# Linear attention and a quantised FFN layer: x tiles ahead of the K and V weights, FFN weights transposed by DMA, Q in super tiles of 256 tokens

**Profiler page.** How to read it: one execution, slowest core, us unless ns; L and a number is a source line. 1 busy time by engine, 2 the same in 40 slices (tenths; PEclk the granted TensorE clock), 3 DMA queues, 4 the chain that set the end, 5 groups by cost and what they waited for, 6 DMA issues and landing times.

```text
span 676.1 us, 10019 instructions; the slowest of 8 cores (671.8 to 676.1 us)
## 1 busy us (share of the span) xinstructions
PE 606.5 (90%) x3008; PEld 281.8 (42%) x3008; DVE 444.1 (66%) x681; ACT 331.6 (49%) x599; POOL 156.7 (23%) x78
## 2 busy tenths in 40 slices
PE   0299999999999999987799999999999999999755
PEld 0144444444444444433344444444444444444321
DVE  3223446656655674452788888888888878888773
ACT  2261333333343333388666566666666666663220
POOL 1000000000000000050244444354444445444230
PEclk9999999999999999989999999999999999999988
DMA  8981348769764443123023464435444353442222
GB/s 187 196 194 30 94 125 187 127 170 189 145 167 124 125 95 94 47 63 125 16 63 128 107 141 94 141 112 131 129 113 140 94 141 97 150 117 90 78 93 78
DMA packets 78915, 80.07 MB, mean 118 GB/s; under 512 B 64144, under 2 KB 64144, under 8 KB 77968
## 3 DMA queue, kind: packets, MB, share of 16 engines
q1 hardware_dynamic: 77568, 71.06, 38.3%
q0 software_dynamic: 1296, 8.39, 8.2%
HBM read 55.57 MB, written 16.78 MB: 107 GB/s over the span
## 4 chain that ended last, share of the span: by engine, by line
PE 74%; DVE 9%; DVEq 4%; DMA 4%; ACT 3%; issue 2%; ACTq 2%; SPq 0%
PE att L278 15%; PE mm L300 14%; PE att L332 14%; PE ffp L342 14%; PE mm L278 13%; DMA xr<-x 4%; DVE y L478 2%; PE kvp L309 2%; DVE am L472 2%; DVEq L545 2%; DVE xdb L480 1%; DVEq L450 1%; ACTq L609 1%; PE ffp L287 1%; PE tr L264 1%
## 5 line engine op out<-in xcount | busy, mean ns | idle before, releaser
L711 POOL TENSOR_TENSOR xr<-xr,kt 128x1024 f32<-128x1024 f32 x32 | 75.7, 2370 | 253.1 <-DVE xdb L480 132.4
L332 PE MATMUL att<-wk_sb,wv_sb 128*128 128x512 bf16 x512 | 121.9, 382 | 9.1 <-DVE xr L541 7.2
L342 PE MATMUL ffp<-wd_sb,ln_tm 128*128 128x512 bf16 x512 | 119.8, 388 | 9.5 <-DVE xr L557 6.2
L300 PE MATMUL mm<-lnT,wq_sb 128*128 128x512 bf16 x512 | 116.0, 379 | 0.0
L278 PE MATMUL mm<-wk_sb,lnT 128*128 128x512 bf16 x480 | 110.4, 383 | 0.0
L278 PE MATMUL att<-wv_sb,lnT 128*128 128x512 bf16 x480 | 109.8, 379 | 0.0
L467 DVE CAST vt<-att 128x512 bf16<-128x512 f32 x60 | 41.5, 691 | 96.7 <-PE att L278 96.7
L715 POOL TENSOR_TENSOR xr<-xr,kt 128x1024 f32<-128x1024 f32 x32 | 75.6, 2363 | 81.1 <-DVE wv_sb L529 57.2
L342 PEld LDWEIGHTS ffp<-wd_sb,ln_tm 128*128 128x128 bf16 x512 | 51.0, 100 | 73.4 <-issue 15.8
L332 PEld LDWEIGHTS att<-wk_sb,wv_sb 128*128 128x128 bf16 x512 | 50.2, 98 | 71.1 <-issue 12.9
L300 PEld LDWEIGHTS mm<-lnT,wq_sb 128*128 128x128 bf16 x512 | 50.0, 98 | 59.4
(11 more groups left out here) (72 smaller groups left out, 567.4 us busy)
## 6 DMA issues: line engine op xcount, KB each, us to landing
xr<-x SPq DMA_DIRECT2D x64, 512.0 KB, 4.3
out<-xr SPq DMA_DIRECT2D x32, 512.0 KB, 2.9
l<-wf SPq DMA_DIRECT2D x8, 512.0 KB, 5.8
wv_sb<-wv POOLq DMA_DIRECT2D x2, 1024.0 KB, 20.0
wq_sb<-wq POOLq DMA_DIRECT2D x2, 1024.0 KB, 11.8
xr<-wp POOLq DMA_DIRECT2D x2, 1024.0 KB, 11.9
wk_sb<-wk POOLq DMA_DIRECT2D x2, 512.0 KB, 11.6
wk_sb<-wk POOLq DMA_DIRECT2D x1, 1024.0 KB, 17.4
```

The source lines that it names most:

```text
L300: m = e.matmul(mm[i % 2], w_cols(wq, c, 128 * c8, 128), lnT[:, c * NTOK + st * 512:c * NTOK + (st + 1) * 512], start=(c == 0), stop=(c == 7))
L332: m = e.matmul(mm[2 + g], qs(8 * st + c)[:, (n % 4) * 128:(n % 4 + 1) * 128], w_half(wk, c, g), start=(c == 0), stop=(c == 7))
L342: m = e.matmul(kvp[g], xdT(n)[:, 128 * c:128 * (c + 1)], w_cols(wd, c, 512 * g), start=(c == 0), stop=(c == 7))
L711: e.tensor_tensor(xs2(n), xs2(n), bp_bc, ALU.add).then_inc(xb, 1)
```

**Old kernel.**

- median of 3 runs: 676.59 us (676.32 to 677.05)
- the profiled execution's own time: 677.76 us
- its span, slowest core (all cores): 676.1 us (671.8 to 676.1)
- TensorE busy: 606.5 us, 90%
- VectorE busy: 444.1 us, 66%
- ScalarE busy: 331.6 us, 49%
- GpSimd busy: 156.7 us, 23%
- mean granted TensorE clock, by core: 0.985 to 0.992 of full speed
- DMA moved: 80.07 MB, mean 118 GB/s

**Computes.**

```python
def attn(x, W_qkv, W_proj, b_proj):              # 16 heads of 64
    q, k, v = split(x @ W_qkv.T)                 # per head
    q, k = exp(-0.5 * q**2), exp(-0.5 * k**2)
    kv = einsum('bhnd,bhne->bhde', k, v)         # over all 4096 tokens
    z = 1.0 / (einsum('bhnd,bhd->bhn', q, k.sum(axis=2)) + 1e-06)
    out = einsum('bhnd,bhde,bhn->bhne', q, kv, z)
    return out @ W_proj.T + b_proj

def ffn(x, weight, bias):
    # both x and weight: blocks of 32 along a row, scaled by max|.|/7.5,
    # rounded to the FP6 (e2m3) grid, and scaled back
    return mx_quantize(x) @ mx_quantize(weight).T + bias

x = x + attn(layernorm(x), W_qkv, W_proj, b_proj)
x = x + ffn(layernorm(x), weight, bias)          # x: (8, 4096, 1024)
```

**Patch.** Three things change.

- At the start, the weights of K and V are issued by GpSimd once x tile 1 has landed, all one behind another; x tile 4 is loaded once the last K weights are there, tile 5 once the first V weights are.
- The eight quantised row tiles of the FFN weight are transposed into `wd` by DMA, issued from SyncE's queue. TensorE's transposes of them and ScalarE's evictions go.
- Q is made for super tiles of 256 tokens in place of 512. A chunk still has 512 columns: two blocks of 128 features by 256 tokens, by 16 matmuls of 256 columns. The denominators are two matmuls of 256 columns. Projection of a tile reads four chunks instead of eight; five are made before the merge and one behind it, and the loop starts with chunk 6 in its iteration 1 (before: eight ahead of the loop, chunk 8 in iteration 0). The buffer of chunks holds 8 in place of 16.

```diff
@@ -176,7 +177,7 @@
         return vt[:, 2048 + (i % 2) * 512:2048 + (i % 2 + 1) * 512]
 
     def qs(i):
-        return wv[:, (i % 16) * 512:(i % 16 + 1) * 512]
+        return wv[:, (i % 8) * 512:(i % 8 + 1) * 512]
 
     def lnT_tile(c, n):
         return lnT[:, c * NTOK + n * 128:c * NTOK + (n + 1) * 128]
@@ -202,17 +203,22 @@
 
     WF0, WFS = 8, 3
     uses = [("x", n) for n in range(HEAD + 1)]
-    uses += [("w", j) for j in range(8)]
     uses.append(("kv", 0))
     use_no = {u: i for i, u in enumerate(uses)}
 
-    def wf_slot(n, lag):
-        j, r = divmod(n - lag - WF0, WFS)
+    def wf_slot(n):
+        j, r = divmod(n - WF0, WFS)
         return j if r == 0 and 0 <= j < 8 else None
 
     def sync_program(e):
         def load(n, dst, s):
             e.dma_start(out=dst, in_=x_d[128 * n:128 * (n + 1), :]).then_inc(xld[s], 16)
+
+        def wd_transpose(j):
+            e.wait_ge(wfq, j + 1)
+            e.dma_start_transpose(
+                out=wd[:].rearrange("p (c o) -> p c o", c=8)[:, :, 128 * j:128 * (j + 1)],
+                in_=xds(j)).then_inc(wtr[j % 2], 16)
 
         for n in range(4):
             load(n, xs1(n), n)
@@ -223,6 +229,10 @@
                     out=lnT[:].rearrange("p (c i) -> p c i", c=8)[:, :, 128 * n:128 * (n + 1)],
                     in_=lns(n)).then_inc(ltr[n % 4], 16)
             if n + 4 < NT:
+                if n == 0:
+                    e.wait_ge(wk_s[2], 16)
+                elif n == 1:
+                    e.wait_ge(wv_s[0], 16)
                 load(n + 4, xs1(n + 4), n % 4)
             else:
                 load(n - 28, xs2(n - 28), n % 4)
@@ -231,6 +241,9 @@
                 if j >= 2:
                     e.wait_ge(wfq, j - 1)
                 e.dma_start(out=l2s(j), in_=wf_d[128 * j:128 * (j + 1), :]).then_inc(wf_s[j % 2], 16)
+            j, r = divmod(n - 10, 3)
+            if r == 0 and 0 <= j < 8:
+                wd_transpose(j)
         e.wait_ge(kvm, NT)
         e.dma_start(out=bp_bc, in_=bp_d.unsqueeze(0).broadcast_to([128, D])).then_inc(bia, 16)
         e.dma_start(out=bf_bc, in_=bf_d.unsqueeze(0).broadcast_to([128, D])).then_inc(bia, 16)
@@ -290,24 +303,31 @@
                              stop=(n == NT - 1 and c in (2, 5, 7)), skip_group_check=True)
             m.then_inc(kvm, 1)
 
+
         def q_chunk(i):
-            st, c8 = divmod(i, 8)
+            st, p = divmod(i, 4)
             if i >= 2:
                 e.wait_ge(qsq, i - 1)
             else:
                 e.wait_ge(ksq, 2 * NT - 1 + i)
-            for c in range(8):
-                m = e.matmul(mm[i % 2], w_cols(wq, c, 128 * c8, 128),
-                             lnT[:, c * NTOK + st * 512:c * NTOK + (st + 1) * 512],
-                             start=(c == 0), stop=(c == 7))
+            for j in range(2):
+                for c in range(8):
+                    m = e.matmul(mm[i % 2][:, 256 * j:256 * (j + 1)],
+                                 w_cols(wq, c, 128 * (2 * p + j), 128),
+                                 lnT[:, c * NTOK + st * 256:c * NTOK + (st + 1) * 256],
+                                 start=(c == 0), stop=(c == 7), skip_group_check=True)
             m.then_inc(qmm, 1)
 
         def den(i):
             e.wait_ge(qex, i + 1)
             if i >= 1:
                 e.wait_ge(zln, i)
-            e.matmul(kvp[2], ksbd[:, 128 * (i % 8):128 * (i % 8 + 1)], qs(i),
-                     start=True, stop=True).then_inc(dmm, 1)
+            for j in range(2):
+                k = 2 * (i % 4) + j
+                m = e.matmul(kvp[2][:, 256 * j:256 * (j + 1)], ksbd[:, 128 * k:128 * (k + 1)],
+                             qs(i)[:, 256 * j:256 * (j + 1)], start=True, stop=True,
+                             skip_group_check=True)
+            m.then_inc(dmm, 1)
 
         def merge(i):
             c, h = i // 2, i % 2
...
@@ -327,14 +347,18 @@
             else:
                 e.wait_ge(mca, 8)
             for c in range(8):
-                if n % 4 == 0 and g == 0:
-                    e.wait_ge(qzc, 8 * st + c + 1)
-                m = e.matmul(mm[2 + g], qs(8 * st + c)[:, (n % 4) * 128:(n % 4 + 1) * 128],
+                if n % 2 == 0 and g == 0 and c % 2 == 0:
+                    e.wait_ge(qzc, 4 * st + c // 2 + 1)
+                o = 256 * (c % 2) + 128 * (n % 2)
+                m = e.matmul(mm[2 + g], qs(4 * st + c // 2)[:, o:o + 128],
                              w_half(wk, c, g), start=(c == 0), stop=(c == 7))
             m.then_inc(mmm, 1)
 
         def ffn(n, g):
             if g == 0:
+                if n == 0:
+                    e.wait_ge(wtr[0], 64)
+                    e.wait_ge(wtr[1], 64)
                 e.wait_ge(xtr[n % 3], 16 * (n // 3 + 1))
                 if n > 0:
                     e.wait_ge(rs2, n)
@@ -375,10 +399,6 @@
             kv_group("k", 1, n)
             kv_acc(n - 1)
             kv_group("v", 0, n)
-            j = wf_slot(n, 1)
-            if j is not None:
-                e.wait_ge(wfq, j + 1)
-                transposes(xds(j), ("w", j))
             kv_group("v", 1, n)
 
 
@@ -389,10 +409,9 @@
         kv_acc(NT - 1)
         q_chunk(2)
         q_chunk(3)
-        q_chunk(4)
         e.wait_ge(kvd, 1)
         transposes(kvbd, ("kv", 0))
-        q_chunk(5)
+        q_chunk(4)
         e.wait_ge(ksd, 1)
         e.wait_ge(wp_s[0], 16)
         e.wait_ge(wp_s[1], 16)
@@ -401,22 +420,15 @@
             if i % 4 == 0:
                 den(i // 4)
             merge(i)
-        q_chunk(6)
-        den(4)
-        q_chunk(7)
-        den(5)
+        q_chunk(5)
 
 
 
         for n in range(NT + 2):
-            i = 2 * n + 8
-            if i < 64:
+            i = 2 * n + 4
+            if 0 < n and i < 64:
                 q_chunk(i)
-                if n == 0:
-                    den(6)
                 q_chunk(i + 1)
-                if n == 0:
-                    den(7)
             if n < NT:
                 proj(n, 0)
             if i < 64:
@@ -494,15 +506,15 @@
             v_evict(1, n)
             if n + 3 < NT:
                 stats1(n + 3)
-            j = wf_slot(n, 0)
+            j = wf_slot(n)
             if j is not None:
                 e.wait_ge(wf_s[j % 2], 16 * (j // 2 + 1))
                 if j >= 2:
-                    e.wait_ge(ttr, use_no[("w", j - 2)] + 1)
+                    e.wait_ge(wtr[j % 2], 16 * (j // 2))
                 quant(l2s(j), xds(j), wfq)
 
 
-        e.wait_ge(ttr, use_no[("w", 7)] + 1)
+        e.wait_ge(wtr[0], 64)
         e.memset(kvbd, 0.0)
         e.drain()
         e.wait_ge(kvm, NT)
@@ -556,13 +568,8 @@
             e.wait_ge(fmm, 2 * n + 2)
             e.tensor_tensor(x, ffp[:], x, ALU.add).then_inc(rs2, 1)
 
-        for i in range(4, 6):
-            normalise_q(i)
         for n in range(NT + 2):
-            i = 2 * n + 8
-            if n == 0:
-                normalise_q(6)
-                normalise_q(7)
+            i = 2 * n + 4
             if 1 <= n <= NT:
                 e.wait_ge(nr2, n)
                 if n >= 3:
@@ -607,8 +614,8 @@
             e.wait_ge(qmm, i + 1)
             e.activation(sqs(i), mm[i % 2], AF.Square).then_inc(qsq, 1)
             e.drain()
-            if i % 8 == 0 and i >= 16:
-                e.wait_ge(mmm, i - 8)
+            if i % 4 == 0 and i >= 8:
+                e.wait_ge(mmm, i - 4)
             e.activation(qs(i), sqs(i), AF.Exp, scale=-0.5).then_inc(qex, 1)
 
         def z_exp(i):
@@ -647,15 +654,12 @@
                 rstd1(n + 2)
             k_half(0, n)
             k_half(1, n)
-            j = wf_slot(n, 1)
-            if j is not None:
-                evict(("w", j), wd[:].rearrange("p (c o) -> p c o", c=8)[:, :, 128 * j:128 * (j + 1)])
 
         for i in range(4):
             q_exp(i)
+        e.wait_ge(wtr[1], 64)
         evict(("kv", 0), kvT.rearrange("p (c i) -> p c i", c=8))
         q_exp(4)
-        q_exp(5)
         for i in range(16):
             if i % 4 == 0:
                 z_exp(i // 4)
@@ -663,19 +667,12 @@
                 e.wait_ge(mcm, i + 1)
                 e.activation(w_half(wk, i // 2, 1), (mm[3] if i % 4 == 1 else kvp[1]), AF.Copy,
                              bias=0.0).then_inc(mca, 1)
-        q_exp(6)
-        z_exp(4)
-        q_exp(7)
-        z_exp(5)
+        q_exp(5)
         for n in range(NT + 2):
-            i = 2 * n + 8
-            if i < 64:
+            i = 2 * n + 4
+            if 0 < n and i < 64:
                 q_exp(i)
-                if n == 0:
-                    z_exp(6)
                 q_exp(i + 1)
-                if n == 0:
-                    z_exp(7)
             if i < 64:
                 z_exp(i)
                 z_exp(i + 1)
@@ -688,14 +685,11 @@
 
 
 
+        e.wait_ge(xld[1], 16)
         e.dma_start(out=wk[:, 0:2048], in_=wk_d[:, 0, 0:2048]).then_inc(wk_s[0], 16)
-        e.wait_ge(xld[0], 16)
         e.dma_start(out=wk[:, 2048:4096], in_=wk_d[:, 0, 2048:4096]).then_inc(wk_s[1], 16)
```

(8 more changed lines are left out.)

**Outcome.** Change in run time: -1.2%.

The changed kernel ran at 0.9882 of the kernel before (95% interval 0.9857 to 0.9906): its two runs took 669.08 and 669.61 us, against a median of 676.82 us (676.32 to 677.65) for the kernel before. That is 7.5 us faster; the forecast was 22 us faster.

A forecast was written before the change was run, and what follows sets the result against it. TensorE was taken to bound nearly everything; 676.6 - 14.1 - 10.5 + 1.3 + 2 = 655.3 us, put at 654.5 because VectorE's queue may recover a little at the turn, range 648 to 661.

The forecast's parts named there:

- the start: Kernel start: tile 4's load waits for all K weights, bytes ahead nearly the same; no change, give or take 2 us.
- the K/V stage: K/V stage: 64 weight transposes leave TensorE for DMA, and waits ahead of them go; 4.9 + 9.2 = 14.1 us won.
- the turn: Between merge and projection: four normalised chunks are enough, not all eight; tile 0 is projected 10.5 us earlier.
- the loop: Four chunks return in the last iterations, giving back 1.3 us; 256-column query matmuls cost 2 us more over all chunks.
- The strongest rival: Query matmuls: weight loads, some 98 ns each, unhidden behind 256 columns; 50 us cost, about 704 us; chance of slower 0.03.
- The 0.8 us: At the turn: VectorE's queue may also recover a little, so the sum of 655.3 became 654.5 us.

**Why the prediction was wrong.**

The direction was right, and the time was not: 654.5 us forecast (648 to 661), 669.3 measured.

**The step that failed, and the main cause: the start was called free.** The prediction saw that TensorE's transposes of x tile 3 follow the statistics of tile 4 on VectorE and that tile 4's load would wait for all K weights, and then argued that the bytes ahead of it are nearly the same, so nothing changes, give or take 2 us. What the runs show in its place: with tile 4's load held until the K weights had landed, TensorE's steady work began 11.5 us later. The transposes of tile 3 began at 43.3 us in place of 31.8 on the slowest core, and at 41.7 in place of 29.9 in the median of the cores. With the order of the start put back, and nothing else, the changed kernel took 660.1 us in place of 669.3; with only the hold on tiles 4 and 5 removed it took 654.6. That this comes so near the 654.5 forecast is luck: its start is 5 us earlier than the old one, and waits for transposed x tiles take as much back. The measured outcome, 7.5 us faster by the runs and 8.6 by the spans of the slowest cores, is 10.5 us won in the K/V stage and 11.7 at the turn, less 11.5 for the start and 2.2 in the loop.

Two things were wrong in the argument about bytes. First, a load that has been issued moves while the others move. Before, tile 4 was issued at 9.9 us and shared the DMA engines with the K weights, so it landed at 29.2, 3.8 us after the last K weights (issued at 7.98, landed 17.4 us later). Second, the DMA engines don't fall idle once the K weights are in. The prediction has them full until 30 us, but its own row for 30 to 40 us in the kernel before shows them full as well (share 1.00, 194 GB/s). In the changed kernel tile 4 was issued when the last K weights had landed (27.4) and needed 13.2 us beside the V weights, which GpSimd had queued already. From 28 to 40 us these rows of the DMA view show how the engines were shared (queue, kind: packets, MB, share of 16 engines):

```profile
q0 software_dynamic: 229, 1.71, 85.8%
q1 hardware_dynamic: 160, 0.60, 14.9%
```

The first is the queue of the weights, with 86% of the engines' time, the second that of the x tiles, with 15%. The Trainium skill (DMA: Bandwidth & Descriptors, Issuing engines are not separate DMA queues) states that DMAs started by different engines run on the same 16 DMA engines and interleave; this trace agrees. The Trainium skill (DMA: Bandwidth & Descriptors, Queues, rings and completion order) states that each engine takes the queues in turn by packets. The profile counts 229 packets of weights (7.5 KB each as written) to 160 of x tiles (3.8 KB); no run here tells whether taking turns is what sets the shares.

Since VectorE takes tile 4's statistics before it normalises tile 3, tile 4's landing sets the start, and it should have been a term of the sum. The trace of the kernel before had both parts: the last K weights land at 25.4 us, and the x loads of the first 60 us have a median of 12.8 us to landing. Together they give 38 us, 9 later than the 29.2 of the kernel before; 40.6 was measured. The start was already set by tile 4 in the kernel before, so there was no slack to hide the hold in.

**The K/V stage: 14.1 us forecast, 10.5 on the slowest core and 12.0 in the medians.** That the transposes (4.9 us) and the waits ahead of them (9.2 us) both go was right. The part that was mis-sized is what DMA transposes of the weights do to the x transposes beside them, which the sum put at nothing: TensorE waited for the transposed x tiles (`lnT`) 3.6 us in three waits on the slowest core, and 14.1 less 3.6 is the 10.5 measured. Over all cores the stage won 12.0 us (median) and the waits were 2.0 (mean). With the weight transposes issued one tile later those waits fell from 2.0 to 0.3 us a core, the stage took 239.1 us in place of 252.6 (13.5 less), and the kernel 665.8 us. The Trainium skill (DMA: Bandwidth & Descriptors, Two DMAs through the same engine are not ordered) says that descriptors within one queue of an engine start in order. The trace agrees as far as it goes: the x transpose issued right behind a weight transpose landed after 7.5 us, the shortest after 3.0.

**The turn: 10.5 us forecast, 11.7 measured.** Right, and for the reason given: four Q chunks in place of eight are normalised ahead of the first projection. From the first Q matmul to the first residual it took 24.1 us in place of 35.8. With the narrower super tiles alone in the kernel before, the time fell by 9.6 us.

**The loop: 3.3 us given back forecast (1.3 for chunks moved to the end and 2 for narrower matmuls), 2.2 measured** on the slowest core, 1.4 in the medians of the cores, and 3.3 in the medians with the narrower super tiles alone in the kernel before. The cores of one run differ by up to 3.6 us in this stage, so the size is loose, and how it splits between the two causes was not measured. The strongest rival, weight loads no longer hidden behind 256 columns at a price of 50 us, did not occur: 32 matmuls of 256 columns took 3.49 us, 109 ns each, against 3.45 us for 16 of 512. The Trainium skill (TensorE: Matmul & The Clock Gate, Back-to-back issue gap) has N/2.4 + 2.5 ns for one isolated matmul of N columns at full clock, by which 256 columns take an estimated 109.2 ns; the 32 in a row here came at that spacing. The same section of the Trainium skill gives about 131 ns for a sustained matmul of 512 columns; here it took 216 ns (3.45 us for 16), and the measurement decides.

**The whole.** With the start of the kernel before put back, the step on the start has nothing left to be wrong about, and with the weight transposes one tile later the waits for transposed x tiles are gone too. The changed kernel with both took 656.0 us, against the 654.5 forecast. In the medians of the cores its K/V stage won 13.8 us (14.1 forecast), its turn 12.1 (10.5), and its last stage gave back 3.0 (3.3). The 0.8 us that the forecast took off besides, for VectorE's queue at the turn, was tested by no run. So the steps that were worked out from rows of the trace came out within 2 us each here, and the start, which was argued without one, missed by 11.5.

**What to carry to other kernels.**

A load that is held until another has landed doesn't only move behind it: its own time to landing starts only there, beside whatever was queued meanwhile. Before a load is delayed, follow who waits for it through the program order of in-order engines; here the statistics of tile 4 stood ahead of tile 3's normalisation, VectorE waited 24.8 us for that one load, and TensorE stood idle for 26.0 us with four x tiles landed. A transfer put on a queue ahead of one that TensorE needs soon is best issued behind it, which took one index and one call here and gained some 3.5 us.

**What the runs showed of the hardware that was not expected.**

Waits for `lnT` can cost more than their length. With the old start, one core waited 2.8 us at about 113 to 116 us; its windows right after (length, busy by engine, granted clock, DMA share, GB/s):

```profile
114.00:116.00 2.00, 0.00 (x0) 0.00 (x0) 1.48 (x4) 0.29 (x1) 0.00 (x0) 1.00 0.59 106
116.00:118.00 2.00, 1.97 (x6) 0.81 (x7) 0.00 (x0) 0.20 (x1) 0.00 (x0) 0.58 1.10 236
118.00:120.00 2.00, 2.00 (x7) 0.73 (x6) 0.00 (x0) 0.55 (x1) 0.00 (x0) 0.57 1.04 208
```

The granted clock fell to 0.58 and 0.57 of full speed, mostly its lower level of 1.2 GHz in place of 2.4, after TensorE had stood still, and the next 16 matmuls took 5.30 us in place of 3.45. It doesn't follow every such wait. With the old start, the clock fell after waits of 2.0 to 3.4 us on four of the eight cores, while on two others waits of 2.6 us left it at full speed. From 50 us to the end of the K/V stage it fell in no profiled run on any core without such a wait before it. The waits of up to 1.3 us on the changed kernel's slowest core had nothing of this (3.61 us for 16). So an early start with unsteady supply gave part of its gain back: with the old start and early weight transposes the K/V stage took 247.3 us in the median, and 238.8 with the waits gone, 8.5 us for 6.2 us of waits (mean of the cores). Why the waits were longer when TensorE started earlier (6.4 and 5.0 us a core against 2.0) was not settled.
